# Attention loop: transposes of 64-row halves into pairs of banks, a ring of two places, and a new order of the loop

### Which function is being tuned?

```python
q = (ht @ Wq + bq).reshape(T, H, HD) / jnp.sqrt(jnp.float32(HD))
k = (hs @ Wk + bk).reshape(S, H, HD)
v = (hs @ Wv + bv).reshape(S, H, HD)
logits = jnp.einsum('thd,shd->hts', q, k)
logits = jnp.where(edge_mask[None] != 0, logits, NEG)
probs = jax.nn.softmax(logits, axis=-1)
ctx = jnp.einsum('hts,shd->thd', probs, v).reshape(T, D)
# then: output projection, residual, layer norm, GELU feed-forward, residual
```

### Which lines change?

The two halves of 64 source rows of each probability block are transposed by separate instructions, rows 0 to 63 into one bank and rows 64 to 127 into another. A unit now has four turns of eight blocks, each filling two banks, in place of eight fulls of four blocks. The banks form two places, (`trA`, `trB`) and (`pv`, `trC`); the value product uses the first bank of a place, which alternates with the unit, and the sum of parts the second. The eight copies per unit stay, three on VectorE and five on ScalarE, each of 128x512, now with runs of 64 elements. The order of the work in a step changes on TensorE, VectorE and ScalarE, and the waits are written on constants.

```diff
-RING = 3
-VECTOR_FULLS = (0, 2, 4)
-SCALAR_FULLS = (1, 3, 5, 6, 7)
+HALF = P // 2
+TURNS = FULLS // 2
+TBLOCKS = NB * ROWS // TURNS
+VECTOR_FULLS = (0, 3, 4)
+SCALAR_FULLS = (1, 2, 5, 6, 7)
...
-        ring = (trA, trB, trC)
+        places = ((trA, trB), (pv, trC))
...
+        def turn_place(u, m):
+            return places[(u + (1, 0, 0, 1)[m]) % 2]
+        def product_place(u):
+            return places[u % 2]
+        def turned_bank(u, j):
+            return turn_place(u, j // 2)[j % 2][:].rearrange("p (s t) -> p s t", t=HALF)
+        def half_of_turned(u, j):
+            c, m = divmod(j // 2, TURNS // ROWS)
+            at = c * P + j % 2 * HALF
+            return probT[:, u % 2, m * TBLOCKS:(m + 1) * TBLOCKS, at:at + HALF]
...
# ScalarE, one step
                 if due(1):
+                    copy_full(i, w - 1, 1)
                     exps(i, ROWS * (w - 1) + 1)
-                    copy_full(i, w - 1, 3)
+                    copy_full(i, w - 1, 2)
+                if due(PV_LAG):
+                    copy_context(i, w - PV_LAG)
                 if due(0):
                     exps(i, ROWS * w)
                 if due(1):
                     copy_full(i, w - 1, 5)
                     copy_full(i, w - 1, 6)
-                if due(PV_LAG):
-                    copy_context(i, w - PV_LAG)
-                if due(1):
                     copy_full(i, w - 1, 7)
-                if due(0):
-                    copy_full(i, w, 1)
...
# VectorE, one step
+                if due(1):
+                    copy_full(i, w - 1, 0)
                 if due(0):
                     masked_min(i, UCH * w)
                     masked_min(i, UCH * w + 1)
                 if due(1):
-                    copy_full(i, w - 1, 2)
+                    copy_full(i, w - 1, 3)
...
+                if due(0):
+                    masked_min(i, UCH * w + 2)
                 if due(1):
                     copy_full(i, w - 1, 4)
                 if due(0):
-                    masked_min(i, UCH * w + 2)
                     masked_min(i, UCH * w + 3)
-                    copy_full(i, w, 0)
...
# TensorE
-                for b in range(4):
-                    col = (j % 4 * 4 + b) * P
-                    mm = pe.transpose(dst[:, b * P:(b + 1) * P], prob[:, PLACE[t % PR], col:col + P], ident[:])
+            def turn_probs(i, u, m):
+                n = i * BU + u
...
+                elif m == 0:
+                    pe.wait_ge(s_evD, len(VECTOR_FULLS) * (n - 1) + 1 + VECTOR_FULLS.index(4))
+                    pe.wait_ge(s_evA, len(SCALAR_FULLS) * (n - 1) + 1 + SCALAR_FULLS.index(5))
+                elif m == 1:
+                    pe.wait_ge(s_evA, len(SCALAR_FULLS) * (n - 1) + 1 + SCALAR_FULLS.index(7))
+                elif m == 2:
+                    pe.wait_ge(s_evA, len(SCALAR_FULLS) * n + 1 + SCALAR_FULLS.index(2))
+                    pe.wait_ge(s_evD, len(VECTOR_FULLS) * n + 1 + VECTOR_FULLS.index(3))
+                elif n >= 1:
+                    pe.wait_ge(s_ctx, n)
+                    wait(pe, s_sumc, (n - 1) // HG)
+                if m % (TURNS // ROWS) == 0:
+                    pe.wait_ge(s_exp, t + 1)
+                place = turn_place(n, m)
+                for b in range(TBLOCKS):
+                    col = (at * TBLOCKS + b) * P
+                    for half in range(2):
+                        rows_of = slice(half * HALF, (half + 1) * HALF)
+                        mm = pe.transpose(place[half][:, b * HALF:(b + 1) * HALF],
+                                          prob[rows_of, PLACE[t % PR], col:col + P], ident[rows_of, rows_of])
...
# the value product waits for the copies of its unit and for the first of the next
+                over = 0 if n == NPAIR * H - 1 else 1
+                pe.wait_ge(s_evD, (n + 1) * len(VECTOR_FULLS) + over)
+                pe.wait_ge(s_evA, (n + 1) * len(SCALAR_FULLS) + over)
+                dst = product_place(n)[0]
...
# TensorE, one step: scores 0, turn 0, scores 1, turn 1, value product, (sum),
# scores 2, turns 2 and 3, scores 3
-                    turn_probs(i, w - 1, 1)
-                    turn_probs(i, w - 1, 2)
+                    turn_probs(i, w - 1, 0)
...
-                    turn_probs(i, w - 1, 3)
+                    turn_probs(i, w - 1, 1)
...
-                if due(1):
-                    turn_probs(i, w - 1, 4)
-                    turn_probs(i, w - 1, 5)
...
-                    turn_probs(i, w - 1, 6)
+                    turn_probs(i, w - 1, 2)
+                    turn_probs(i, w - 1, 3)
...
-                    turn_probs(i, w - 1, 7)
-                if due(0):
-                    turn_probs(i, w, 0)
```

More of the change, by code:

```diff
@@ L310, in wait, with sum_at @@
             eng.wait_ge(s, value)
[L312 to L347, removed]
+        def turn_place(u, m):
[8 more added lines that the diff above has]
+            return probT[:, u % 2, m * TBLOCKS:(m + 1) * TBLOCKS, at:at + HALF]
+        def sum_at(v):
+            return min(HG * (v + 1), NPAIR * H - 1)
         block = ctx.enter_context(nc.Block())
@@ L895, in copy_full @@
                 wait(act, s_trA, (i * BU + u) * len(SCALAR_FULLS) + at + 1)
[L896 to L899, removed]
+                act.activation(half_of_turned(u, j), turned_bank(u, j), ACT.Copy).then_inc(s_evA, 1)
             def copy_context(i, u):
@@ L906, in copy_context @@
                     wait(act, s_sum, i * (BU // HG) + u // HG)
-                act.activation(cpart[:, u % CR, :], pv[:, 0:PAIR], ACT.Copy).then_inc(s_ctx, 1)
+                act.activation(cpart[:, u % CR, :], product_place(u)[0][:, 0:PAIR], ACT.Copy).then_inc(s_ctx, 1)
             def step(i, w, first, over):
@@ L937, in _ @@
             high(7, 1)
-            copy_full(0, 0, 1)
             for w in range(1, BU):
@@ L1109, in copy_full @@
                 wait(dve, s_trD, (i * BU + u) * len(VECTOR_FULLS) + at + 1)
[L1110 to L1113, removed]
+                dve.tensor_copy(half_of_turned(u, j), turned_bank(u, j)).then_inc(s_evD, 1)
             def masked_min(i, n):
@@ L1140, in copy_sum @@
                 wait(dve, s_cst[v % 2], 16 * (i * (BU // HG // 2) + v // 2))
-                dve.tensor_copy(csum[:, v % 2, :], ring[sum_index(v) % RING][:, 0:PAIR]).then_inc(s_sumc, 1)
+                at = sum_at(i * (BU // HG) + v)
+                dve.tensor_copy(csum[:, v % 2, :], product_place(at)[1][:, 0:PAIR]).then_inc(s_sumc, 1)
             def denominators(i, p):
@@ L1183, in _ @@
             low(7)
-            copy_full(0, 0, 0)
             for w in range(1, BU):
@@ L1269, in gelu_low @@
                                       gelh[:, f, :].bitcast(F32), ALU.subtract).then_inc(s_gl, 1)
-            copy_full(TRIPS, -1, 2)
+            copy_full(TRIPS, -1, 0)
+            copy_full(TRIPS, -1, 3)
             middle(0)
@@ L1388, in scores @@
                 mm.then_inc(s_qk, 1)
[L1390 to L1403, removed]
-                for b in range(4):
-                    col = (j % 4 * 4 + b) * P
-                    mm = pe.transpose(dst[:, b * P:(b + 1) * P], prob[:, PLACE[t % PR], col:col + P], ident[:])
-                mm.then_inc(mine, 1)
+            def turn_probs(i, u, m):
+                n = i * BU + u
+                c, at = divmod(m, TURNS // ROWS)
+                t = ROWS * n + c
+                if n == 0 and m == 0:
+                    pe.wait_ge(s_lo, len(STEPS) * DC)
+                elif n == 0 and m == 1:
+                    pe.wait_ge(s_tc, len(STEPS) * DC)
+                elif m == 0:
[18 more added lines that the diff above has]
+                                          prob[rows_of, PLACE[t % PR], col:col + P], ident[rows_of, rows_of])
+                        if b == TBLOCKS - 1:
+                            mm.then_inc(s_trD if 2 * m + half in VECTOR_FULLS else s_trA, 1)
@@ L1409, in context @@
             def context(i, u):
                 h = u % H
-                wait(pe, s_evD, (i * BU + u + 1) * len(VECTOR_FULLS))
-                wait(pe, s_evA, (i * BU + u + 1) * len(SCALAR_FULLS))
-                wait(pe, s_ctx, i * BU + u)
+                n = i * BU + u
+                over = 0 if n == NPAIR * H - 1 else 1
+                pe.wait_ge(s_evD, (n + 1) * len(VECTOR_FULLS) + over)
+                pe.wait_ge(s_evA, (n + 1) * len(SCALAR_FULLS) + over)
+                dst = product_place(n)[0]
@@ L1417, in context @@
                         sblk = HG * k + j
-                        mm = pe.matmul(pv[HD * j:HD * (j + 1), 0:PAIR], vals[:, sblk, h * HD:(h + 1) * HD],
+                        mm = pe.matmul(dst[HD * j:HD * (j + 1), 0:PAIR], vals[:, sblk, h * HD:(h + 1) * HD],
                                        probT[:, u % 2, sblk, :], start=(k == 0), stop=(k == NB // HG - 1))
@@ L1422, in sum_parts @@
             def sum_parts(i, v):
[L1424 to L1430, removed]
+                v = i * (BU // HG) + v
+                pe.wait_ge(s_ctx, HG * (v + 1))
```

(7 more changed lines are left out.)

### Where does the old version spend its time?

One profiled execution on the slowest core, in us unless ns is written; L12 is line 12 of the kernel. 1 busy time (PEld: TensorE's weight loads), 2 busy tenths in 40 slices (PEclk: granted clock), 3 DMA queues, 4 the chain that ended last, 5 costly groups with the idle time before them and its releaser, 6 DMA issues.

```text
span 669.5 us, 14919 instructions
## 1 busy us (share of the span) xinstructions
PE 651.3 (97%) x5625; PEld 501.0 (75%) x5625; DVE 554.1 (83%) x1036; ACT 526.2 (79%) x802; POOL 258.2 (39%) x388
## 2 busy tenths in 40 slices
PE   5999999999999999999999999999999998999998
PEld 3565677777777777777777777777777776789887
DVE  6998788888888888888988888888889888766733
ACT  3666789999899998999899998999999975443541
POOL 3585065026305601640362056026305651622511
PEclk9999999999999999999999999999999999999999
DMA  9988810610060033006001500420080222220110
GB/s 310 342 193 214 296 31 9 186 14 1 9 190 9 9 129 71 1 10 190 9 2 42 156 10 10 158 41 2 10 296 12 65 72 56 80 94 19 45 64 32
DMA packets 55600, 58.45 MB, mean 87 GB/s; under 512 B 19533, under 2 KB 46954, under 8 KB 53354
## 3 DMA queue, kind: packets, MB, share of 16 engines
q1 hardware_dynamic: 55530, 57.50, 29.7%
HBM read 42.74 MB, written 8.46 MB: 76 GB/s over the span
## 4 chain that ended last, share of the span: by engine, by line
PE 90%; DVE 3%; POOL 2%; ACT 1%; issue 1%; DMA 1%; SPq 1%; DVEq 0%; POOLq 0%
PE score L1385 18%; PE pv L1418 18%; PE trB L1406 12%; PE trC L1406 12%; PE trA L1406 11%; PE score L1515 2%; PE score L1336 1%; PE trA L1539 1%; PE trB L1539 1%; PE trA L1541 1%; PE trB L1541 1%; PE trA L1540 1%; PE trB L1540 1%; PE trA L1432 1%; PE pv L1539 1%
## 5 line engine op out<-in xcount | busy, mean ns | idle before, releaser
L1133 DVE CUSTOM_DVE_ANT_0 prob<-score,mask 128x1024 f32<-128x1024 f32 x256 | 302.4, 1218 | 24.2 <-PE score L1385 20.7
L882 ACT ACTIVATE prob<-prob,minrow 128x2048 f32<-128x2048 f32 x128 | 256.3, 2002 | 4.3 <-POOL minrow L755 2.2
L1385 PE MATMUL score<-kst,qst 128*128 128x512 f32 x512 | 183.0, 439 | 0.5 <-DMA qst<-parts_scr 0.5
L755 POOL TENSOR_SCALAR minrow<-minhalf 128x1 f32<-128x1 f32 x128 | 36.9, 288 | 298.5 <-DVE minhalf L1133 259.7
L688 POOL TENSOR_SCALAR mask<-mask 128x256 f32<-128x256 int32 x112 | 120.7, 1077 | 8.9
L1418 PE MATMUL pv<-probT,vals 128*32 128x256 f32 x2048 | 123.8, 382 | 0.0
L1406 PE MATMUL trB<-ident,prob 128*128 128x128 f32 x704 | 107.8, 276 | 1.4 <-ACT prob L882 0.9
L1406 PE MATMUL trC<-ident,prob 128*128 128x128 f32 x704 | 107.0, 274 | 0.6 <-DVE probT L1111 0.3
L1406 PEld LDWEIGHTS trB<-ident,prob 128*128 128x128 f32 x704 | 82.4, 140 | 28.0 <-issue 8.7
L1406 PEld LDWEIGHTS trC<-ident,prob 128*128 128x128 f32 x704 | 83.0, 140 | 20.6 <-ACT prob L882 6.2
L1406 PE MATMUL trA<-ident,prob 128*128 128x128 f32 x640 | 96.9, 274 | 0.1
(11 more groups left out here) (154 smaller groups left out, 813.2 us busy)
## 6 DMA issues: line engine op xcount, KB each, us to landing
mask<-in_adj SPq DMA_DIRECT2D x8, 2048.0 KB, 9.4
qst<-parts_scr SPq DMA_DIRECT2D x28, 256.0 KB, 9.9
kst<-qst SPq DMA_DIRECT2D x48, 128.0 KB, 2.5
parts_scr<-mask SPq DMA_DIRECT2D x6, 512.0 KB, 5.7
ctx_scr<-csum SPq DMA_DIRECT2D x16, 128.0 KB, 2.0
mask<-in_L_gnn_W SPq DMA_DIRECT2D x2, 1024.0 KB, 6.5
htin<-in_L_gnn_h_target SPq DMA_DIRECT2D x4, 512.0 KB, 4.2
mask<-in_x SPq DMA_DIRECT2D x4, 512.0 KB, 4.1
```

Of the source, the lines that this page charges most:

```text
L755: pool.tensor_scalar(minrow[:, t % (MR // 2):t % (MR // 2) + 1], minhalf[:, 2 * t % MR:2 * t % MR + 1], minhalf[:, (2 * t + 1) % MR:(2 * t ...
L882: act.activation(a, a, ACT.Exp, bias=minrow[:, t % (MR // 2):t % (MR // 2) + 1], scale=-1.0, accum_out=denrow[:, p % 2, c, h:h + 1]).then_ ...
L1133: dve.tensor_tensor_reduce(out=prob[:, PLACE[t % PR], half * CH:(half + 1) * CH], in0=score[n % 2][:], in1=mask[:, p % 2, c, half * CH:(ha ...
L1385: mm = pe.matmul(score[n % 2][:, k * GT:(k + 1) * GT], qst[:, p % 2, h, c * P:(c + 1) * P], kst[:, h, at:at + GT], start=True, stop=True)
```

### How fast was the old version?

| | |
|---|---|
| time, median of 3 (lowest to highest) | 672.9 us (671.53 to 672.93) |
| the profiled execution, its own time and its span | 671.25 us, 669.5 us |
| TensorE busy, matmul / weight load | 651.3 us (97%) / 501.0 us (75%) |
| VectorE / ScalarE / GpSimd busy | 554.1 (83%) / 526.2 (79%) / 258.2 us (39%) |
| chain that ended last, TensorE's share | 90% |
| granted TensorE clock | 1.00 |

### What did the forecast say?

TensorE bounds the loop at 7.51 us a step; after the change it needs 6.5 to 7.4 and ScalarE binds, 7.05 taken. 0.46 less over some 62 steps gives 28 us: 645 us, range 630 to 685 eight times in ten.

### Faster or slower?

The kernel now needs 0.74% more time.

The changed kernel takes 677.97 us (median of 7 runs, 674.44 to 679.64), the kernel before 672.9 us (7 runs, 671.42 to 673.21). The ratio is 1.0074, with a 95% interval of 1.0049 to 1.0099: slower by 0.7%. The profiled execution took 678.54 us, with a span of 676.7 us.

A forecast was written before the change was run, and what follows sets the result against it.

The forecast's parts named there:

- a unit of 7.05 us in place of 7.51: Loop step: forecast 7.05 us, bound by ScalarE at 6.8 plus a little waiting, 0.46 less than before.
- The halves run side by side: TensorE's transposes: 64-row halves overlap like the value product's column quarters, so turning falls from 3.67 us to 1.8 to 2.6.
- the old turning: TensorE's transposes in one step of the kernel before, taken as 3.67 us.
- The feared other outcome: TensorE: halves don't overlap, turning stays 3.7 us, five more shape changes add 0.75 a step; 719 us; slower given 0.29.
- Changes of array shape cost up to 0.15 us each: TensorE: seven shape changes a step instead of two, 0.15 us each, so up to 0.75 us more.
- The ring and the order cost nothing: New ring, four uses of two places with waits on older copies: none seen that holds ScalarE; no cost counted.
- forecast net of 0.46: Loop step: the whole gain forecast, 0.46 us less at 7.05 us a step.
- ScalarE then binds at 6.8 plus a little waiting ... I see none that holds ScalarE: Loop step after the change: ScalarE's 6.8 us busy time sets the pace, no ring wait holding it; 7.05 us taken.
- the forecast 28 us: Whole loop: 0.46 us less a step over some 62 steps, 28 us gained.

### Why was the prediction wrong on the sign?

The forecast was 645 us, by a unit of 7.05 us in place of 7.51; the kernel took 678 us, 5 us more than before. Point by point:

- **The halves run side by side: right.** One pair of halves goes per 0.06 us, a turn of 16 in about 0.5, so four turns take 2.0 us where 1.8 to 2.6 was forecast. (The forecast took the old turning as 3.67 us a unit; the chain of the kernel before has 3.8, for a second bank there took 0.57 us.) The Trainium skill, "TensorEngine Tiling (Array Packing)", key properties, says that row tiles load and multiply in parallel; the trace agrees. The feared other outcome, halves one after the other, didn't come.
- **Changes of array shape cost up to 0.15 us each: about right.** In the chain, the first half of a turn behind a score pair takes 0.20 us, the following ones 0.06.
- **The ring and the order cost nothing: wrong.** With the ring and order of the change but whole 128x128 transposes, the kernel took 694.4 us, 3.3% more than before, in units of 7.90 us against 7.57. Score pairs stand back to back there, and the one behind them starts 0.71 us after the turn before it in place of 0.36, until VectorE has emptied a score buffer. So the halves' gain, 0.66 us a unit between that kernel and the one with halves and without the disturbance below, was larger than the forecast net of 0.46, and half of it went here.
- **"ScalarE then binds at 6.8 plus a little waiting ... I see none that holds ScalarE": this is the step that failed.** The waits were searched in the code of the ring alone, and the DMAs were left out of the sum. (ScalarE's longest wait in the loop before, read as 0.53 us, was 0.8.) Once per eight units the reciprocals of the softmax are stored, 8 KB in 2048 elements of 4 bytes. While that store lands, TensorE's signals come up to 4 us late, ScalarE and VectorE wait 1.2 to 3.7 us for banks already turned, and the seven units take 8.66 to 11.82 us in place of 7.13: 22.5 us together, more than the 20 us that the shorter unit brings (0.33 us times 62); three of the units just behind take 7.63 to 7.96 us besides. Without the store's disturbance a unit takes 7.24 us, of which ScalarE is busy some 6.85: its other waiting is 0.4 us, where 0.25 was forecast.

The main cause of the outcome is this store meeting the denser stream of TensorE instructions. With the store alone written as 128 runs of 64 bytes, the changed kernel took 653.7 us, 0.973 of the kernel before (0.972 to 0.975), all seven waits gone; the same edit in the kernel before left it at 671.5 us (ratio 1.000). With the 4-byte store kept and the changed kernel's TensorE stream thinned to 21 and 24 instructions per us from 29, by leaving out half of the transposes or three quarters of the value product, the waits went or fell to 1.3 us at most (TensorE then also had slack, 90 and 82% busy, which may be a part of it); with whole transposes, 19 instructions per us, the longest at a store was 1.2 us. What inside the chip the store and the signals share was not found, nor whether the hold is there in an execution that is not recorded.

Without the disturbance the change would have been a gain of 2.7%, less than the forecast 28 us (4.2%), for the ring's and the order's cost.

### What carries over to other kernels?

A transfer that is small in bytes and that nobody waits for can still stop the loop: look at its packets, not its kilobytes, and at what else lands when a wait recurs every n-th unit. When a change makes one engine's stream of instructions denser, expect such neighbours, harmless so far, to show. And take the parts of a change one by one before judging it: here one part gave 0.66 us a unit, another took 0.33, and a line that the change never touched took the rest.

### What did the runs show of the hardware?

- An 8 KB store in 4-byte elements, issued at 264.47 us, had its landing marks (the signals of the DMA engines) from 272.6 to 275.5, 8 to 11 us after; the same 8 KB in runs of 64 bytes landed in 1.9 us.
- A signal of TensorE can come long after its matmul. In the changed kernel the median is 0.29 us from the matmul's start, and at the stores up to 4.17, while the records show later matmuls starting. So a matmul's recorded end is no evidence that its waiters were let go. The Trainium skill, "Perfetto Trace Analysis", section on the TensorE instruction, says that the end is estimated and that the signal is sent once PSUM has acknowledged the writes; this trace agrees in that the two lie microseconds apart.
- The granted clock fell to half, 1.2 GHz, for 3.4 to 6.8 us in or behind the four longest of these waits, in which TensorE stood idle for 2.2 to 2.7 us. From 265 to 290 us of the changed kernel the mean was 0.93:

```profile
265.00:290.00 25.00, 21.12 (x310) 13.54 (x306) 18.64 (x31) 19.71 (x29) 14.05 (x17) 0.93 0.04 2
```
